# One loop over node groups for normalisation, tables and edge ranges, and two chunks gathered ahead of the scatters

## What was changed

The three phases become `front_phase`, whose loop over the 14 groups is written out. Group g of the loop clears four pieces of `spread`, normalises, makes the tables, compares the block heads (now 512, blocks of 392) for group g + 2, gathers the blocks of that group, and counts in those of group g. Counting moves in part to TensorE (a product with ones) and ScalarE (a sign for each element). The attention scores of the tables come from TensorE by weights folded ahead. The first edge of a node is taken from a search one column wider, in place of a trip through DRAM. `edge_phase` of layer 0 gathers its first two chunks, then waits for the clears, then issues the 98 scatters, with the destination rows loaded into buffers of the phase.

```diff
@@ front_phase (new), ScalarE: clears and signs
+            for g in range(NG):
+                for n in range(4):
+                    clear(g * 4 + n)
+                act.wait_ge(cen_ready, g + 1)
+                act.activation(sq[:, :, :], cen[:, :, :], ACT.Square).then_inc(sq_ready, 1)
+                act.wait_ge(var_ready, g + 1)
+                act.activation(v7[:, :], v7[:, :], ACT.Sqrt).then_inc(std_ready, 1)
+                act.wait_ge(hT_ps, g + 1)
+                act.activation(hT[:, :], psA[:, 0:GT * P], ACT.Copy).then_inc(hT_ready, 1)
+                act.wait_ge(e_ps, g + 1)
+                act.activation(rT[:, :], psA[:, 0:GT * P], ACT.Relu, bias=bsum8[:, 0:1], scale=0.8).then_inc(r_ready, 1)
...
+                act.wait_ge(fine_in[g % 2], 16 * (sum(columns(i).stop - columns(i).start for i in range(g % 2, g + 1, 2))))
+                if g >= 1:
+                    act.wait_ge(sign_used, g)
+                for n in range(cols.start, cols.stop):
+                    last = act.activation(sign[:, n - cols.start, :], fine[g % 2][:, n - cols.start, :], ACT.Sign, bias=half_up[:, n:n + 1], scale=-1.0)
+                last.then_inc(sign_ready, 1)
@@ front_phase, VectorE's loop
+            for g in range(NG):
+                norm(g)
+                if g >= 1:
+                    table(g - 1)
+                if g + 2 < NG:
+                    block_of(g + 2)
+                if g >= 1:
+                    count(g - 1)
+                if g == 4:
+                    edges()
+                if g == 11:
+                    weights_and_sources()
@@ front_phase, TensorE's loop
+            for g in range(NG):
+                q = g % 2
+                pe.wait_ge(h_ready, g + 1)
...
+                for t in range(GT):
+                    last = pe.transpose(psA[:, t * P:(t + 1) * P], h[q][:, t, :], k.ident[:, :])
+                last.then_inc(hT_ps, 1)
+                if g + 2 < NG:
+                    find(g + 3)
+                pe.wait_ge(hT_ready, g + 1)
+                pe.matmul(psA[:, 0:512], wsum[:, :], hT[:, 0:512], start=True, stop=True)
+                pe.matmul(psA[:, 512:GT * P], wsum[:, :], hT[:, 512:GT * P], start=True, stop=True).then_inc(e_ps, 1)
...
+                for t in range(GT):
+                    last = pe.matmul(psC[:, t * 256:(t + 1) * 256], hT[:, t * P:(t + 1) * P], k.w0[:, :], start=True, stop=True)
+                last.then_inc(tab_ps, 1)
+                pe.wait_ge(r_ready, g + 1)
+                for t in range(GT):
+                    at = q * 84 + t * 12
+                    pe.matmul(psS[:, at:at + 12], hT[:, t * P:(t + 1) * P], wsc[:, :], start=True, stop=False)
+                    last = pe.matmul(psS[:, at + 8:at + 12], rT[:, t * P:(t + 1) * P], k.attn_cols[:, :], start=False, stop=True)
+                last.then_inc(self_ps, 1)
@@ edge_phase, GpSimd
-            with pool.Fori(0, TURNS) as i:
-                for q in range(BUFS):
+            def turn(i, chunks=range(BUFS)):
+                for q in chunks:
...
+            turn(0, range(2))
+            if layer == 0:
+
+                pool.wait_ge(k.cleared, 4 * k.NG * 16)
+                for n, (tile, lo, hi) in enumerate(args):
+                    pool.wait_ge(arg_in[n], 16)
+                    for t in range(hi - lo):
+                        row = tile[:, t * 132:(t + 1) * 132] if n == 2 else tile[:, t, :]
+                        pool.indirect_dma_start(k.spread, bass.IndirectOffsetOnAxis(ap=k.start_row[:, lo + t:lo + t + 1], axis=0), row, None).then_inc(sent[n], 16)
+            turn(0, range(2, BUFS))
+            with pool.Fori(1, TURNS) as i:
+                turn(i)
@@ kernel(), the blocks of the search
-    block = min(b for b in range(1, EP + 1) if EP % b == 0 and b * b >= EP)
+    block = EP // (4 * P)
```

More of the change, by code:

```diff
@@ L111, in block, with front_phase @@
         return self.stack.enter_context(self.nc.Block())
[L117 to L122, removed]
-        lastd_i = ph.sb("lastd_i", [P, P], I32)
[L124 to L132, removed]
-        zrow = ph.sb("zrow", [1, 192])
[L134 to L139, removed]
+def front_phase(nc, k, a):
+    S, NT, NG = k.S, k.NT, k.NG
+    BN, BW = a["dst_blocks"].shape
+    KB = BN // P
+    TW = 264
+    pieces = [(0, 2), (2, 5), (5, 9), (9, NG)]
+    with Phase(nc, "front") as ph:
+        N3 = [P, GT, D]
+        s7, m7, v7, r7 = (ph.sb(x, [P, GT]) for x in ("s7", "m7", "v7", "r7"))
+        cen, sq = ph.sb("cen", N3), ph.sb("sq", N3)
+        h = [ph.sb(f"h{q}", N3) for q in range(2)]
+        hT, rT = ph.sb("hT", [P, GT * P]), ph.sb("rT", [P, GT * P])
+        tab = [ph.sb(f"tab{q}", [P, GT, TW]) for q in range(2)]
+        fine = [ph.sb(f"fine{q}", [P, GT + 1, BW], I32) for q in range(2)]
+        sign = ph.sb("sign", [P, GT + 1, BW], BF)
+        below = ph.sb("below", [P, KB, GT * P], BF)
+        nodeT = ph.sb("nodeT", [P, (GT + 1) * P])
+        g7 = ph.sb("g7", [P, NG])
+        coarse_i, coarse = ph.sb("coarse_i", [P, KB], I32), ph.sb("coarse", [P, KB])
+        coff = ph.sb("coff", [P, NG, KB])
+        blk, blk_i = ph.sb("blk", [P, NT + 1]), ph.sb("blk_i", [P, NT + 1], I32)
+        signs, cnt = ph.sb("signs", [P, NT + 1]), ph.sb("cnt", [P, NT + 1])
+        has, tmp = ph.sb("has", [P, NT]), ph.sb("tmp", [P, NT])
+        one_bf, half_up = ph.sb("one_bf", [P, 1], BF), ph.sb("half_up", [P, NT + 1])
+        w0T = ph.sb("w0T", [P, 2 * D])
+        b0c, b0b = ph.sb("b0c", [P, 2]), ph.sb("b0b", [P, 2, P])
+        wsum, bsum8, a02 = ph.sb("wsum", [P, D]), ph.sb("bsum8", [P, 1]), ph.sb("a02", [P, HEADS])
+        wsc, bsc = ph.sb("wsc", [P, 12]), ph.sb("bsc", [P, 12])
+        misc = [ph.sb(f"misc{n}", [P, S]) for n in range(3)]
+        lastd_i = ph.sb("lastd_i", [P, P], I32)
+        lastd_f, mlow, col = ph.sb("lastd_f", [P, P]), ph.sb("mlow", [P, P]), ph.sb("col", [P, P])
+        part, rowf, segs = ph.sb("part", [P, 1]), ph.sb("rowf", [P, 1]), ph.sb("segs", [P, 1])
+        zrow = ph.sb("zrow", [1, 192])
+        wfull, acol = ph.sb("wfull", [P, D]), ph.sb("acol", [P, 8])
@@ L152, in setup_phase @@
[L152 to L158, removed]
+        fb_part, pick = ph.sb("fb_part", [3, 4 * D], BF), ph.sb("pick", [P, 3])
+        psA, psC = ph.ps("psA", [P, 1024]), ph.ps("psC", [P, 2048])
+        psS, psF = ph.ps("psS", [P, 512]), ph.ps("psF", [P, 512])
+        coarse_in, w_in, dst_in, dma_in = (ph.sem(x) for x in ("coarse_in", "w_in", "dst_in", "dma_in"))
@@ new lines, in front_phase @@
+        x_in = [ph.sem(f"x_in{n}") for n in range(len(pieces))]
+        attn_zero, attn_in, acol_in, cut_in, src_in = (ph.sem(x) for x in ("attn_zero", "attn_in", "acol_in", "cut_in", "src_in"))
+        pool_step, dve_step, pe_step = ph.sem("pool_step"), ph.sem("dve_step"), ph.sem("pe_step")
+        zeros_ready = ph.sem("zeros_ready")
+        zero_ready, zero_out = ph.sem("zero_ready"), ph.sem("zero_out")
+        misc_free, src_free, src_split, src_out, cut_arg, cut_cos = (
+            ph.sem(x) for x in ("misc_free", "src_free", "src_split", "src_out", "cut_arg", "cut_cos"))
@@ new lines, in front_phase @@
+        below_ready, found, blk_ready = ph.sem("below_ready"), ph.sem("found"), ph.sem("blk_ready")
+        fine_in = [ph.sem(f"fine_in{q}") for q in range(2)]
+        sign_ready, sign_used = ph.sem("sign_ready"), ph.sem("sign_used")
+        cen_ready, sq_ready, var_ready, std_ready = (ph.sem(x) for x in ("cen_ready", "sq_ready", "var_ready", "std_ready"))
+        h_ready, hT_ps, hT_ready, e_ps, r_ready = (ph.sem(x) for x in ("h_ready", "hT_ps", "hT_ready", "e_ps", "r_ready"))
+        tab_ps, self_ps, tab_ready = ph.sem("tab_ps"), ph.sem("self_ps"), ph.sem("tab_ready")
@@ L159, in setup_phase @@
+        tab_out = [ph.sem(f"tab_out{q}") for q in range(2)]
         block = ph.block()
-        loads = [
-            (dst_i[:, :], a["dst"]), (lastd_i[:, :], a["dst_last"].to_broadcast([P, P])),
-            (k.X[:, :, :], a["x"].rearrange("(p t) c -> p t c", t=NT)),
+        dst_i, dst_f, eqf = misc[0][:, :].bitcast(I32), misc[1], misc[2]
+        dist, dgt, src_i = misc[0], misc[1], misc[2][:, :].bitcast(I32)
+        x_v = a["x"].rearrange("(p t) c -> p t c", t=NT)
+        weights = [
             (k.w0[:, 0:D], a["L0_gnn_W_src"]), (k.w0[:, D:2 * D], a["L0_gnn_W_dst"]),
+            (w0T[:, 0:D], a["L0_gnn_W_src_T"]), (w0T[:, D:2 * D], a["L0_gnn_W_dst_T"]),
@@ L178, in setup_phase, with group, columns @@
             (k.lnb[:, :], a["L3_gnn_ln_bias"].to_broadcast([P, D])),
-            (dist[:, :], a["edge_weight"]), (srcT_i[:, :], a["src_T"].rearrange("o (p s) -> (o p) s", s=S)),
-            (k.coarse_i[:, :], a["dst_coarse"].to_broadcast([P, a["dst_coarse"].shape[1]])),
         ] + [(fb[:, j * D:(j + 1) * D], a["L2_gnn_fb2"].to_broadcast([3, D])) for j in range(4)]
+        def group(g):
+            return slice(g * GT, (g + 1) * GT)
+        def columns(g):
+            return slice(0 if g == 0 else 1 + g * GT, 1 + (g + 1) * GT)
```

(255 more changed lines are left out.)

592 lines of the change are left out of this document (58 added, 534 removed).

## What the kernel has to compute

```python
h = jnp.maximum(_layernorm(x, axis=-1), 0.0)          # (12500, 128)
feat_src = (h @ W_src + b_src).reshape(N, H, D)       # H = 4, D = 32
feat_dst = (h @ W_dst + b_dst).reshape(N, H, D)
e = feat_src[s_idx] + feat_dst[d_idx]                 # edges, and one self loop per node
e = jnp.where(e > 0, e, 0.2 * e)
score = jnp.einsum('ehd,hd->eh', e, attn)
# softmax of the scores over the edges of a node, weighted sum of feat_src, relu, x = x + ...
```

## Baseline

| | before |
|---|---|
| median of 3 runs | 10830.38 us (10829.41 to 10833.85) |
| profiled execution, its own time | 10848.42 us |
| span of the profile | 10846.5 us |
| GpSimd busy | 7808.2 us (72%) |
| VectorE busy | 6065.2 us (56%) |
| TensorE matmul busy | 5367.3 us (49%) |
| ScalarE busy | 2238.6 us (21%) |
| 16 DMA engines, mean | 1389.65 MB moved, 128 GB/s over the span |

### One profiled run, no edit

One profiled execution on the slowest core, in us unless ns is written; L12 is line 12 of the kernel. 1 busy time (PEld: TensorE's weight loads), 2 busy tenths in 40 slices (PEclk: granted clock), 3 DMA queues, 4 the chain that ended last, 5 costly groups with the idle time before them and its releaser, 6 DMA issues. The chain is left out here.

```text
span 10846.5 us, 100083 instructions
## 1 busy us (share of the span) xinstructions
PE 5367.3 (49%) x25095; PEld 4378.7 (40%) x25095; DVE 6065.2 (56%) x14776; ACT 2238.6 (21%) x4220; POOL 7808.2 (72%) x7005
## 2 busy tenths in 40 slices
PE   3016565565275555555554157776775433333330
PEld 2016565565254444444443134443343333333330
DVE  7827777777574444444443455454554345545545
ACT  2001111111243333333332023332332300000003
POOL 0567777777668888888888347777776677777775
PEclk7557777777555555555555556566666655555555
DMA  6835555555255555555554544333433244444442
GB/s 257 310 116 188 187 191 180 185 188 185 87 112 98 87 87 87 87 87 87 87 90 63 138 138 128 127 127 122 128 123 100 57 111 118 112 119 118 111 119 83
DMA packets 602450, 1389.65 MB, mean 128 GB/s; under 512 B 172359, under 2 KB 427644, under 8 KB 551444
## 3 DMA queue, kind: packets, MB, share of 16 engines
q0 software_dynamic: 401696, 474.45, 23.7%
q1 hardware_dynamic: 192284, 805.69, 21.0%
q10 hardware_dynamic: 8064, 105.98, 2.4%
HBM read 750.32 MB, written 635.28 MB: 128 GB/s over the span
## 5 line engine op out<-in xcount | busy, mean ns | idle before, releaser
L1428 POOL DMA_INDIRECT e_row<-tab,e_sidx x3136 | 2996.6, 956 | 1226.8 <-issue 974.5
L1765 POOL DMA_INDIRECT by_src<-e_sums,e_to x1568 | 2505.5, 1598 | 531.2 <-issue 420.0
L1428 POOL DMA_INDIRECT e_row<-tab0s,e_sidx x1568 | 1510.5, 963 | 479.1 <-issue 477.8
L1530 DVE SCALAR_TENSOR_TENSOR e_row<-e_row,e_kb 128x132 f32<-128x132 f32 (+1 forms) x4536 | 1619.7, 357 | 161.5
L1896 PE MATMUL e_sps<-e_f,e_same 128*128 128x128 f32 x3136 | 769.2, 427 | 1135.8 <-issue 1087.1
L1611 PE MATMUL e_eT<-ident,e_row 128*128 128x128 f32 x3136 | 710.5, 312 | 1232.9 <-DMA e_row<-tab0s,e_sidx 1232.9
L1637 PE MATMUL e_scp<-wet,e_eft 16*128 16x4 f32 x3136 | 677.5, 349 | 1293.6 <-DMA e_eft<-in_edge_attr_T 1293.6
L1637 PEld LDWEIGHTS e_scp<-wet,e_eft 16*128 16x128 f32 x3136 | 672.8, 327 | 1298.5 <-issue 670.4
L1896 PEld LDWEIGHTS e_sps<-e_f,e_same 128*128 128x128 f32 x3136 | 706.2, 330 | 1177.2 <-issue 1113.7
L1275 DVE SCALAR_TENSOR_TENSOR e_f<-e_f,e_kb 128x132 f32<-128x132 f32 x3024 | 1080.7, 357 | 109.2
L1611 PEld LDWEIGHTS e_eT<-ident,e_row 128*128 128x128 f32 x3136 | 549.4, 219 | 1236.8 <-issue 1236.8
(11 more groups left out here) (280 smaller groups left out, 7544.2 us busy)
## 6 DMA issues: line engine op xcount, KB each, us to landing
rows<-e_row SPq DMA_DIRECT2D x112, 1904.0 KB, 7.0
e_f<-spread SPq DMA_DIRECT2D x112, 1848.0 KB, 7.7
spread<-zero_rows ACTq DMA_DIRECT2D x56, 1848.0 KB
rows<-e_row SPq DMA_DIRECT2D x56, 1792.0 KB
e_attr<-in_edge_attr_T SPq DMA_DIRECT2D x56, 896.0 KB, 11.3
e_row<-tab,e_sidx POOLq DMA_INDIRECT x3136
by_src<-e_zero SPq DMA_DIRECT2D x98, 480.0 KB
n_part<-by_src SPq DMA_DIRECT2D x98, 448.0 KB, 6.3
```

Source lines behind the costliest of these rows:

```text
L1428: pool.indirect_dma_start(R[q][:, j, 0:GC], None, table, bass.IndirectOffsetOnAxis(ap=sidx[q][:, j:j + 1], axis=0)).then_inc(rows_in[q], 16)
L1530: ch.link(v.scalar_tensor_tensor(out=rq[:, j, 0:SUM], in0=prev, scalar=kb[q][:, j:j + 1], in1=rq[:, j, 0:SUM], op0=ALU.mult, op1=ALU.add))
L1765: pool.indirect_dma_start(k.by_src[j % SUMS], bass.IndirectOffsetOnAxis(ap=to[q][:, j:j + 1], axis=0), sums[q][:, j, :], None, compute_op= ...
```

## On the chip

The kernel now needs 1.7% less time.

| | before | after |
|---|---|---|
| median | 10829.9 us (4 runs, 10826.05 to 10833.85) | 10639.65 us (4 runs, 10637.37 to 10641.99) |
| profiled execution, its own time | 10848.42 us | 10641.63 us |
| span of the profile | 10846.5 us | 10639.8 us |
| VectorE busy | 6065.2 us | 5824.5 us |
| GpSimd busy | 7808.2 us | 7721.2 us |

The ratio is 0.9825 (95% interval 0.9813 to 0.9837), which is 190 us.

A forecast was written before the change was run, and what follows sets the result against it. GpSimd's issue of gathers was taken to bound layer 0; 385 + 12 + 71 + 124 us put its third chunk at about 592 us, 190 us earlier than 782, giving 10,640 us, range 10,578 to 10,705 us.

The forecast's parts named there:

- GpSimd's list of gathers sets layer 0: Layer 0's edges: GpSimd's issue of 1,568 gathers binds, 1.27 us each, so reaching the third chunk earlier saves as much.
- The DMA engines' bytes set the merged loop, near 400 us: Merged loop ahead of the scatters: the bytes stay, so the loop runs at the DMA engines' pace, clears ending near 410 us.
- The sum of DMA shares over the old phases, 417 us: Three old stages: DMA busy shares 0.48, 0.71 and 0.85 give 30 + 187 + 201 = 417 us.
- ScalarE would be held at the issue of the clears: Merged loop: a queue with much outstanding stops ScalarE, which issues the clears, so the loop ends near 385 us.
- a stall of 7.53 us behind a large load: Kernel before: one issue behind the load of X took 7.53 us, read as a queue stopping its engine.
- if ScalarE were not held: Merged loop: the case where issuing clears does not stop ScalarE, with a saving of about 240 us.
- 20 us a group by the engines alone, 315 us in all: Merged loop: the engines alone would allow about 20 us a group, since VectorE's 221 and 201 us shrink and overlap.
- The two chunks fill the wait for the clears: Start of layer 0's edge phase: two chunks gathered ahead, 71 us, fill the wait for the clears before the scatters.
- The sum: Up to layer 0's third chunk: 385 + 12 joint + 71 two chunks = 468, plus 124 scatters, about 592 us.
- The other side: Merged loop: gathers, stores and clears obstruct each other, over 33 us a group; at 42, near 10,850 us; slower: chance 0.03.

## Afterwards

### Why the prediction was right, and the steps that were not

**The main cause.** The kernel went from 10829.9 to 10639.65 us, because everything that precedes the first layer's scatters now runs together, and with less work for VectorE. In the old order setup, normalisation with tables, and the range search took 561.6 us in three phases. VectorE was busy for 221 of 263 us and 201 of 236 us in the second and third, while the 16 DMA engines were busy for 0.48, 0.71 and 0.85 of the three; 11.7 us passed between the last scatter and the next phase. In the merged loop VectorE works for 211 us in place of 452, the DMA engines are at 0.94 to 1.01 in each 100 us, and the next phase starts at 404.2 us. That is 169 of the 181 us by which GpSimd came earlier to the gathers that follow the scatters, those of the third chunk of 28 columns. Another 12 came off the 98 scatters, which before waited, group by group, for copies of their indices (12.3 us in all). No run separates the merging from the lighter work. The merging alone could not have given this, as VectorE's old 452 us are more than the 404 us that the merged phase took.

**GpSimd's list of gathers sets layer 0.** Right. 1,568 gathers took 1507.9 us with 479.0 us of idle time before them, as before (1510.5 and 479.1), and the third chunk's lead of 181.4 us was still 183.5 us at the last gather (2698.3 to 2514.9 us). The medians differ by 190; the last 7 us are not placed.

**The DMA engines' bytes set the merged loop, near 400 us.** Right in the main, and shown. With 42 of the 56 clears moved behind the loop, the next phase began at 268 us, and the scatters then waited 132.7 us for those clears; the kernel took 10650.5 us. The sum of DMA shares over the old phases, 417 us, was the number that placed the end of the clears, forecast near 410 us and over by 413. The sum is not a hard limit on the kernel: with only the last twelve clears moved, and the same bytes ahead of the scatters, the kernel took 10618.4 us, 21 us less than with none moved. The Trainium skill, "DMA: Bandwidth & Descriptors", section "Issuing engines are not separate DMA queues", says that DMAs of the scalar, sync and gpsimd queues run on the same 16 engines and interleave. This trace agrees: clears of one queue held the table stores of another, whose issue took up to 26.0 us with all clears in the loop and at most 1.1 us with a quarter of them.

**ScalarE would be held at the issue of the clears.** Wrong, and the failed step of the prediction. It took a stall of 7.53 us behind a large load as a sign that the issuer of the many bytes would be stopped. In the merged loop a clear's issue took ScalarE 1.6 us at most. SyncE was stopped: up to 26.0 us for one table store, 32.3 us for one load, and VectorE waited 125.1 us, in four pieces, for stores of tables. The prediction had also said what it expected if ScalarE were not held: a saving of 240 us. ScalarE was not held, and the saving was 190 us. So the number came out by another path than the one it was built on, and that part is luck: the loop was slowed to about the pace of its clears, but through SyncE and VectorE. ScalarE can be held: issuing 42 clears in a row took it 169.6 us.

**20 us a group by the engines alone, 315 us in all.** Too long: with three quarters of the clears out of the loop a group took 15.4 us and the next phase began at 268 us. It did not enter the time, because the clears in the loop held it longer.

**The two chunks fill the wait for the clears.** Wrong in its effect. With the scatters put first again and the merged loop kept, the kernel took 10644.99 us, 5 us more; the scatters then waited 8.9 us, for destination rows. The clears had landed by 413 us at the latest, 9 us into the phase. By the prediction's own figures there was little to fill, with the clears over at 410 us and the phase starting at 397. I read this as the loop being held to the clears' own pace by its late table stores, since each group's clears are issued at its head and the last of them went out at 366.7 us; that reading was not tried by itself.

**The sum.** The loop's phase was put at 385 us and the joint's end at 397; the phase after it began at 404.2 and the first gather at 406.6, so this term was 7 to 10 us too short. VectorE finished the last table at 391.9 us and then worked on constants until 402.3. The two chunks were put at 71 us (69.9), the scatters at 124 (123.7), and the third chunk at 592 (600.2). The other side, groups of over 33 us because stores, clears and gathers obstruct each other, did not come: they do obstruct each other, but the 14 groups end within some 392 us, 28 us each.

**The order of the loads.** The constants' loads stand ahead of the first table store in SyncE's list, and the first wait of 36.4 us looks like their fault. With these loads spread between the stores the first store went out at 58.4 us in place of 111.0, but a load behind it held SyncE for 30.3 us, the waits were five of 128.8 us in all, and the kernel took 10634.3 us. A wait at a full resource is not priced by what stands directly before it.

### What to carry to other kernels

When phases are merged, add up the DMA share times the length of each: that sum is an estimate of how long the merged phase takes when it moves the same bytes, and here it was within 5% (417 against 404 us, where the work of the engines would have allowed about 268). It is no exact floor, as the phase came out shorter than the sum. A high share alone does not show that the DMA engines bind: with three quarters of the clears gone it was still 0.90 to 0.95 in the first 200 us, and nothing waited for a store. What showed it was taking the bytes away. In this loop the waits for stores moved when the order of loads was changed and went when the clears went, and bytes taken from the end of a loop free no more than the waits that come after them (12 of 56 clears, at an estimated 4.5 us each, were 54 us of DMA time, and gave 21 us). A fill for a wait is worth only what that wait would have cost without it, which was 5 us here for 70 us of gathers.

### What the runs showed of the hardware

Issue on a DMA queue can be held to the pace of the transfers: 42 clears of 1848 KB, issued in a row by ScalarE, took 169.6 us to issue (4.0 us each), and the wait for them ended some 43 us after the last issue. With only the last twelve clears behind the loop, these were issued in 13.9 us (1.2 us each). The timeline of ScalarE's queue, and the window of this stretch with 416 GB/s:

```profile
267.73 169.56 ACTq L1297 DMA_DIRECT2D spread<-zero_rows  x42
```

```profile
270.00:480.00 210.00, 0.00 (x0) 0.00 (x0) 0.47 (x2) 1.28 (x1) 52.90 (x56) 0.50 1.00 416
```

With the DMA engines at 1.01 the two issuing queues were not held alike: a table store with rows of 528 bytes held SyncE for up to 26.0 us, a clear with 14,784 bytes a partition held ScalarE for 1.6 us at most. Whether the number of pieces or the queue makes the difference was not tried. The Trainium skill, "Perfetto Trace Analysis", section "DMA Instruction — HWDGE (DVE, Sync)", says that the profiled window of a DMA instruction is its issue and not the movement of the data. The 42 clears, the last of which landed 43 us after the last issue, agree.

From 270 to 480 us of the kernel with 42 clears behind the loop, a stretch with hardly anything but clears, the DMA engines were busy at 1.00 for 416 GB/s, while the loop of the kernel as changed, where table stores and gathers of smaller pieces run among the clears, was at 1.01 for 376 to 378. So a busy share and a rate do not convert into each other with one factor, and the 417 us above are a sum of shares.
